# Expert blocks of a mixture-of-experts layer: turning the inner rows with a transposing DMA instead of TensorE

**Profiler page.** One profiled execution on the slowest core, in us unless ns is written; L12 is line 12 of the kernel. 1 busy time (PEld: TensorE's weight loads), 2 busy tenths in 40 slices (PEclk: granted clock), 3 DMA queues, 4 the chain that ended last, 5 costly groups with the idle time before them and its releaser, 6 DMA issues.

```text
span 597.1 us, 12477 instructions
## 1 busy us (share of the span) xinstructions
PE 549.8 (92%) x4082; PEld 408.5 (68%) x4083; DVE 425.2 (71%) x831; ACT 304.4 (51%) x470; POOL 225.9 (38%) x279
## 2 busy tenths in 40 slices
PE   7899999999998999989699779998999998988991
PEld 4788888888897888868366546665666664643371
DVE  2979988887989889998378545544446662988693
ACT  4857664656555564645444323443333333678380
POOL 2000131505035550555536484744445541830022
PEclk9999999999999999989799988999999999999687
DMA  7995246273544526443310171226332214400003
GB/s 251 315 327 204 76 149 218 78 227 139 168 164 159 184 80 220 142 143 90 89 36 20 46 247 38 56 65 203 80 89 62 63 45 159 141 0 1 1 22 120
DMA packets 58659, 73.36 MB, mean 123 GB/s; under 512 B 15796, under 2 KB 48948, under 8 KB 58612
## 3 DMA queue, kind: packets, MB, share of 16 engines
q1 hardware_dynamic: 53844, 62.42, 32.6%
q0 software_dynamic: 4768, 10.30, 5.6%
HBM read 60.94 MB, written 11.76 MB: 122 GB/s over the span
## 4 chain that ended last, share of the span: by engine, by line
PE 54%; DVE 16%; issue 11%; POOL 9%; ACT 6%; DMA 2%; SPq 0%; POOLq 0%; ACTq 0%; DVEq 0%
PE psum_half L1375 5%; PE psum_half L1376 5%; PE psum_half L1377 5%; PE psum_half L916 4%; PE psum_half L918 4%; PE psum_half L917 4%; DVE ffn_area L820 3%; PE psum_half L1398 3%; PE psum_half L1400 3%; PE psum_half L1399 3%; PE psum_half L1385 2%; DVE moe_area L820 2%; DVE hid_hl L810 2%; DVE hid L802 2%; PE psum_half L939 2%
## 5 line engine op out<-in xcount | busy, mean ns | idle before, releaser
L916 PE MATMUL psum_half<-xt_area,ffn_area 128*128 128x256 f16 x512 | 139.5, 273 | 1.9 <-DVE ffn_area L787 1.4
L918 PE MATMUL psum_half<-xt_area,ffn_area 128*128 128x256 f16 x512 | 139.6, 273 | 0.0
L917 PE MATMUL psum_half<-xt_area,ffn_area 128*128 128x256 f16 x512 | 139.5, 273 | 0.0
L939 PE MATMUL psum_half<-ffn_area,hid_hl 128*128 128x256 f16 x256 | 70.3, 275 | 5.7 <-ACT E_out L565 5.6
L602 ACT ACTIVATE gelu_g<-psum_half 128x512 f32<-128x512 f32 x64 | 37.9, 592 | 73.4 <-PE psum_half L918 73.3
L942 PE MATMUL psum_half<-ffn_area,hid_hl 128*128 128x256 f16 x256 | 70.4, 275 | 0.0
L941 PE MATMUL psum_half<-ffn_area,hid_hl 128*128 128x256 f16 x256 | 70.4, 275 | 0.0
L1375 PE MATMUL psum_half<-moe_area,ffn_area 128*128 x156 | 60.7, 389 | 6.0 <-DVE ffn_area L1238 4.9
L820 DVE SCALAR_TENSOR_TENSOR ffn_area<-stage,ffn_area 128x1024 f16<-128x1024 f32 x46 | 60.8, 1338 | 3.0 <-ACT ffn_area L615 2.3
L1376 PE MATMUL psum_half<-moe_area,ffn_area 128*128 x156 | 60.7, 389 | 0.0
L1377 PE MATMUL psum_half<-moe_area,ffn_area 128*128 x156 | 60.5, 388 | 0.0
(11 more groups left out here) (257 smaller groups left out, 1157.7 us busy)
## 6 DMA issues: line engine op xcount, KB each, us to landing
stage<-in_Wi SPq DMA_DIRECT2D x16, 1024.0 KB, 4.9
stage<-in_guT SPq DMA_DIRECT2D x8, 1024.0 KB, 5.8
stage<-in_Wo SPq DMA_DIRECT2D x7, 1024.0 KB, 6.4
ffn_area<-moe_rows SPq DMA_DIRECT2D x16, 256.0 KB, 4.5
xt_area<-in_dnT SPq DMA_DIRECT2D x6, 512.0 KB, 7.2
xb_sb<-in_x SPq DMA_DIRECT2D x8, 256.0 KB, 2.8
residual_rows<-xb_sb SPq DMA_DIRECT2D x8, 256.0 KB, 7.2
xn_rows<-XN SPq DMA_DIRECT2D x8, 256.0 KB, 7.5
```

What stands on the lines that cost most here:

```text
L916: nc.tensor.matmul(o, wh[:, k, f], XTh[:, k, tok], start=(k == 0), stop=False)
L917: nc.tensor.matmul(o, wh[:, k, f], XTl[:, k, tok], start=False, stop=False)
L918: last = nc.tensor.matmul(o, wl[:, k, f], XTh[:, k, tok], start=False, stop=(k == KD - 1))
L939: nc.tensor.matmul(pD[:, t, 0:D], hh, woh[:, f, :], start=(p % PAIRS == 0 and c == 0), stop=False)
```

**Starting point.**

| what | value |
|---|---|
| time, median of 3 runs | 596.22 us (596.17 to 599.38) |
| the profiled execution's own time, and its span | 598.88 us, 597.1 us |
| mean granted TensorE clock | 0.964 of full speed |
| busy over the span: TensorE matmul, VectorE, ScalarE, GpSimd | 92%, 71%, 51%, 38% |
| busy in 290 to 320 us (written-out blocks, routing in between): TensorE, VectorE, ScalarE | 25.84, 17.60, 12.60 of 30 us |
| busy in 380 to 410 us (blocks, most of them of the loop): TensorE, VectorE, ScalarE | 30.00, 12.80, 12.30 of 30 us |
| float32 transposes of the product (L1385) | 156, 273 ns each by the record, 4 in 0.44 us on the chain |

**Computes.**

```python
for eid in range(N_EXPERTS):                      # 8 experts, top 2 of them per token
    xe = xf * dense_gate[:, eid:eid + 1]          # 2048 tokens x 256
    gate, up = jnp.split(xe @ gate_up_w[eid].T, 2, axis=-1)
    hidden = jax.nn.silu(gate) * up               # 512 inner columns
    out = out + hidden @ down_w[eid].T
return x + out.reshape(B, S, D)
```

**Change tried.** The up half rotates over three PSUM banks. The product stays in SBUF: ScalarE writes its high part, VectorE its low part, and one transposing DMA, issued on ScalarE's queue, turns both (128 rows x 1024 two-byte elements, 256 KB) into a buffer of the block's place among three. A one-element activation stands ahead of the issue. TensorE no longer turns the product, except in the last two blocks, and runs the down product of block j-2 behind the gate/up matmuls of block j. The copy out and the scatter move one block later. The gate/up matmuls of the next block wait for silu, no longer for the product.

```diff
-        pX, pH = pG[1], pL[1]
+        pX, pH = pG[1], pR
+        up_banks = [pL[0], pL[1], halves[1][:, 1, :]]
+        TURNED = NBLK - 2
+        turned_in = [sem(f"turned_in{u}") for u in range(UNR)]
...
+        h_at = [adapt[:, base + n * KE * P:base + (n + 1) * KE * P].bitcast(F16) for n in range(2 * UNR)]
+        h_split = [h_at[u].rearrange("p (h f) -> p h f", h=2) for u in range(UNR)]
+        hT = [h_at[UNR + u].rearrange("p (h k s) -> p h k s", h=2, k=KE) for u in range(UNR)]
...
-            def block(j, last=False):                                  # ScalarE
+            def block(j, u, last=False):
                 act.wait_ge(gu_done, 2 * j + 1)
                 nc.scalar.activation(sg, pG[0][:, :], ACT.Silu,
                                      scale=tab[:, bass.ds(j * 4, 1)]).then_inc(silu_done, 1)
                 if not last:
                     split_x(j + 1)
-                if isinstance(j, int) and 0 < j < SHOWN:
-                    emit(j - 1)
+                if isinstance(j, int) and 1 < j < SHOWN:
+                    emit(j - 2)
...
-                act.wait_ge(ht_done, j + 1)
-                nc.scalar.activation(hT[:, 0], pH[:, :].rearrange("p (k s) -> p k s", k=KE),
-                                     ACT.Copy).then_inc(hth_done, 1)
+                if not (isinstance(j, int) and j < UNR):
+                    act.wait_ge(dnb_done, j - UNR + 1)
+                if isinstance(j, int) and j >= TURNED:
+                    act.wait_ge(ht_done, j - TURNED + 1)
+                    nc.scalar.activation(hT[u][:, 0], pH[:, :].rearrange("p (k s) -> p k s", k=KE),
+                                         ACT.Copy).then_inc(hth_done, 1)
+                else:
+                    act.wait_ge(hm_done, j + 1)
+                    nc.scalar.activation(h_split[u][:, 0], hm, ACT.Copy).then_inc(hth_done, 1)
+                    act.wait_ge(htl_done, j + 1)
+                    nc.scalar.activation(tiny[:, 53:54], ones[:, 0:1], ACT.Copy)
+                    nc.scalar.dma_start_transpose(hT[u].rearrange("p h k s -> p (h k) s"), h_at[u]).then_inc(turned_in[u], 16)
...
-                nc.vector.scalar_tensor_tensor(hm, pL[0][:, :], tab[:, bass.ds(j * 4 + 1, 1)], sg,
+                nc.vector.scalar_tensor_tensor(hm, up_banks[u], tab[:, bass.ds(j * 4 + 1, 1)], sg,
                                                ALU.mult, ALU.mult).then_inc(hm_done, 1)
                 if not last:
                     split_x(j + 1)
                 if not first and not between:
-                    emit(i if u else i - 1, (u - 1) % UNR)
+                    emit(i if u == 2 else i - 1, (u - 2) % UNR)
...
                 dve.wait_ge(hth_done, j + 1)
-                nc.vector.tensor_tensor(hT[:, 1], pH[:, :].rearrange("p (k s) -> p k s", k=KE), hT[:, 0],
-                                        ALU.subtract).then_inc(htl_done, 1)
+                if isinstance(j, int) and j >= TURNED:
+                    nc.vector.tensor_tensor(hT[u][:, 1], pH[:, :].rearrange("p (k s) -> p k s", k=KE), hT[u][:, 0],
+                                            ALU.subtract).then_inc(htl_done, 1)
+                else:
+                    nc.vector.tensor_tensor(h_split[u][:, 1], hm, h_split[u][:, 0], ALU.subtract).then_inc(htl_done, 1)
...
                 pe.wait_ge(xl_done, j + 1)                             # TensorE, gate_up
                 if not (isinstance(j, int) and j == 0):
-                    pe.wait_ge(hm_done, j)
-                for h, bank in enumerate((pG[0], pL[0])):
+                    pe.wait_ge(silu_done, j)
+                for h, bank in enumerate((pG[0], up_banks[u])):
...
-                pe.wait_ge(htl_done, j + 1)                            # TensorE, down
+                if isinstance(j, int) and j >= TURNED:
+                    pe.wait_ge(htl_done, j + 1)
+                else:
+                    pe.wait_ge(turned_in[u], i * 16 + 16)
...
                 if not last:
+                    transpose_x(i + 1 if u == UNR - 1 else i, (u + 1) % UNR)
+                if not (isinstance(j, int) and j < 2):
+                    down(i if u == 2 else i - 1, (u - 2) % UNR)
+                if not last:
                     pe.reg_load(expert[(u + 1) % UNR], be_i[0:1, bass.ds(j + 1, 1)])
-                    transpose_x(i + 1 if u == UNR - 1 else i, (u + 1) % UNR)
-                if not first:
+                if last:
                     down(i, u - 1)
-                transpose_h(j)
+                if isinstance(j, int) and j >= TURNED:
+                    transpose_h(j)
```

**Effect.** The kernel now needs 4.1% more time.

| | before | after |
|---|---|---|
| median | 597.65 us (596.17 to 599.38, 4 runs) | 621.64 us (618.37 to 626.15, 4 runs) |
| ratio, 95% interval | | 1.0411 (1.036 to 1.0461) |
| span of the profiled execution, its mean clock | 597.1 us, 0.964 | 619.3 us, 0.961 |

The account below looks back on a forecast made before the run. TensorE bounded the steady blocks before (4.55 us); after the change ScalarE's in-order loop would, at 5.5 us. Sum: 596 + 20 (loop) + 0 (written-out blocks) + 1 (last blocks, scatter) - 6 (edges) = 611 us, range 584 to 648.

Parts of the forecast that it names:

- the ring: Steady blocks: silu, product, high part, low part (2.73 us), some 1.1 us more and the issue, one after another: 5.5 us.
- the rest: In ScalarE's loop: handovers, the one-element activation and VectorE's copy out ahead of the low part, some 1.1 us.
- 1.7 us of issue: Transposing DMA's issue on ScalarE, ahead of the next silu: an estimate between 0.56 us (plain issue) and 4.5 us.
- The loop: The 21 loop blocks: 5.5 us each, 0.95 us over the 4.55 us of before, a loss of 20 us.
- The written-out blocks: The 18 written-out blocks: TensorE has idle time to give and the missing transposes pay part; loss put at nothing.
- The edges: Last two blocks and later scatter cost 1 or 2 us; shorter TensorE stretch at the loop's edges gives back some 6 us.
- The 16 us at most: Upper bound of the gain: transposes of 0.44 us taken off TensorE's chain in 37 of 39 blocks.

**Why the prediction was right in its direction, near in its sum by luck, and wrong in where the time goes.**

**What was forecast.** 611 us (584 to 648), slower; measured 621.64 us. ScalarE's order would make a ring of silu, product, high part, low part and issue, longer than TensorE's block of 4.55 us.

**The main cause.** The transposing DMA's issue holds ScalarE's queue for 1.25 us per block, ahead of the next silu, and closes the ring. Without the DMA the kernel took 596.95 us (ratio to the kernel before 1.0022, against 1.0411 with it). With two plain ScalarE copies of 1.58 us in its place, and no DMA, it took 616.13 us (1.0306): some 16 to 17 of the 23 us between the kernel with and without the DMA are ScalarE's time alone. That matches a chain of waits in the loop that passes from the product over the high part, low part, issue and silu to the next product, 4.66 us a turn, with no TensorE in it.

**The ring: mechanism right, size off.** The forecast was 2.73 us of operations, 1.1 us for the rest and 1.7 us of issue, 5.5 us. Measured were 0.76 + 0.64 + 0.70 + 0.70 = 2.80 us, 0.20 us for the one-element activation, 1.06 us for the rest of the issue, which begins with that activation, and 0.60 us of handovers, the gaps between one engine's end and the next one's start: 4.66 us. VectorE's copy out, counted as a part of the ring, runs while ScalarE writes the high part and adds nothing. The issue was taken as 1.7 us, between one plain issue and eight, and the rest as 1.1 us; they are 1.25 us, which takes in the one-element activation, and 0.60 us. A plain DMA of the same size in its place had an issue of 0.51 us. The Trainium skill, "DMA: Bandwidth & Descriptors", section "Issuing engines are not separate DMA queues", says that the time it takes to initiate a DMA is usually small relative to the DMA itself. Here it was 1.25 us beside 4.0 us from issue to landing (median), and in the steady blocks it stood on the chain of waits where the transfer didn't.

**The loop: 20 us of loss forecast, 4.5 us measured.** That follows from the ring's size: 4.63 us against 4.55 us per block, and one stall on a gather (9.72 us after, 6.61 us before, at the same block) makes 3.1 us of the 4.5 us.

**The written-out blocks (the first 18, with routing work in between): no loss forecast, 15.6 us measured.** This is the step that failed. The forecast took TensorE's idle time there (4 us in 30) as slack to give. But TensorE's idle time isn't the slack of the ring. VectorE's routing work stands ahead of the low part, the issue behind it, silu behind the issue: the routing came into the ring together with the issue. The routing and the wait without the issue cost little: with the wait kept and no DMA these blocks took 94.30 us, with the wait gone too 92.58 us, before 95.16 us; with the issue's time put back by two copies, 111.54 us. Moving the routing behind the low part, with the DMA, gave only 3.5 us of it back, since VectorE then has it ahead of the next product; moving the issue behind the next silu gave 9.8 us and cost 4.3 us in the loop.

**The edges: 1 us of cost and 6 us of gain forecast, 2.7 us of cost measured.** No gain showed. From silu of block 38 to the first load of the rows behind the blocks it took 521.61 - 509.13 = 12.48 us, before 499.39 - 489.63 = 9.76 us: behind the last gate/up matmuls TensorE now runs three down products where it ran two, and two copies out with their scatters are left where one was. The gain at the edges, the last term of the sum, had no row under it, and it was wrong.

So the sum was 10 us low and its parts missed by more: +20 was forecast and +4.5 measured in the loop, 0 and +15.6 ahead of it, -5 and +2.7 at the end. The loop's loss was put 15.5 us too high and that of the written-out blocks 15.6 us too low; that the two cancel is luck.

**The 16 us at most.** The forecast's upper bound of the gain, 37 blocks x 0.44 us of transposes, was never there to have. With no turning at all, no DMA and no wait for the low part, the kernel took 594.01 us, 0.5% under before (0.9917 to 0.9984). The loop blocks reached 4.15 us, but not all of them.

**The transfer.** It wasn't in the forecast. Once ScalarE's time is accounted for, 6 to 8 us are left. The longest stall of the loop is at a gather. Its block took 9.72 us in the changed kernel, 10.29 us (one block later) with the routing moved behind the low part, and 12.51 us with the issue moved behind the next silu, the three kernels that turn by DMA. In the six kernels that don't, it took 4.74 to 7.80 us, before 6.61 us. These are single profiles, and the gather also meets eight loads of 256 KB; so that the transfer delays it is likely and not shown by an experiment of its own. The bytes alone seem to cost nothing: with a plain DMA of the same 256 KB the stretch from the one-element activation to silu was 0.73 us and the ratio 1.0089. On a straight line between no DMA (0.39 us, 1.0022) and one copy (1.06 us, 1.0187), both with no transfer, that stretch would give 1.0107, an estimate. The transposing DMA lies 1.3 points above the line through one and two copies. That points to its 39072 small packets, or to the turning itself, which no run tells apart. With the issue moved behind silu TensorE waited 17.1 us for gathers, in the changed kernel 11.8 us and before 4.6 us. With no DMA and no wait for the low part it was 9.1 us, in waits of at most 2.1 us. The gathers are the next bound behind the issue, with the transfer or without it.

**What to carry to other kernels.**

Before an operation is moved to a DMA, write down which engine issues it and what stands behind the issue in that engine's order: here 1.25 us of issue, which no row of busy time shows, cost more than the 0.44 us that it took from TensorE. Idle time of the busiest engine isn't slack for another engine's ring; add up the ring with all that stands in it in program order, other work's instructions included. To test an issue's cost without its transfer, put work of the same length in its place, and measure the length from the instruction ahead to the one behind, not from the record of the issue.

**What the runs showed of the hardware that was not expected.**

- A transposing DMA of 128x1024 two-byte elements holds the issuing queue for 1.25 us (1247 to 2032 ns, 37 issues), a plain one of the same size on the same queue for 0.51 us. With the transposing one, the activation behind the issue started 1.48 us (mean) after the start of the one-element activation ahead of it.
- The same 9.70 MB cost 39072 packets and 9.5% of the DMA engines' span when turned, 5328 packets and 4.4% when copied. The Trainium skill, "Advanced Engine Details and Errata", section "X-Bar Transpose (TRN2)", says that transposing DMAs are as fast as regular ones on this chip. The time that the packets took was about twice as long here, and the measurement decides; for the plain one no time to landing is on record.
- Landing took 4.0 us in the median (3.1 to 12.1 us), and TensorE's waits in the changed kernel show none for it: the distance of two blocks covered it.
